# A graph layer on one core: keys' products moved to the edge steps, clears one per step, stores in pairs

**Profiler page.** The page is one execution under the profiler, slowest core; times in us unless marked ns, Lnnn a source line. Parts: engine busy times, 40 slices in busy tenths (PEclk is TensorE's granted clock), DMA queues, the critical chain, the costliest instruction groups (busy, mean ns, idle before and its releaser), DMA issues. The chain is left out here.

```text
span 1735.0 us, 26741 instructions
## 1 busy us (share of the span) xinstructions
PE 1146.9 (66%) x6583; PEld 868.1 (50%) x6583; DVE 1041.3 (60%) x2649; ACT 567.7 (33%) x1372; POOL 853.0 (49%) x881
## 2 busy tenths in 40 slices
PE   6968455555576767668667677576666766767871
PEld 4646233333455545556455555455545554545651
DVE  6745246447565655656657566565567565666657
ACT  4433222220332333423334233333333332333540
POOL 0600535535565556555565565555556556566000
PEclk8989667666887888878898888887988889888995
DMA  7566554434444444444444444444544444445204
GB/s 221 175 158 176 148 145 128 122 92 108 118 119 125 114 113 120 117 120 113 111 127 112 121 118 117 118 114 112 126 109 124 116 118 120 114 115 132 56 1 148
DMA packets 166018, 210.85 MB, mean 122 GB/s; under 512 B 51163, under 2 KB 130587, under 8 KB 165871
## 3 DMA queue, kind: packets, MB, share of 16 engines
q0 software_dynamic: 39984, 110.94, 25.3%
q1 hardware_dynamic: 125991, 99.41, 20.5%
HBM read 165.93 MB, written 44.30 MB: 121 GB/s over the span
## 5 line engine op out<-in xcount | busy, mean ns | idle before, releaser
L734 POOL DMA_INDIRECT ring<-feat_d,idx x832 | 817.7, 983 | 637.5 <-issue 479.7
L1623 PE MATMUL bank<-ring,hot 128*64 128x265 f32 x1664 | 320.8, 544 | 284.8 <-issue 156.5
L1623 PEld LDWEIGHTS bank<-ring,hot 128*64 128x64 f32 x1664 | 178.0, 193 | 411.1 <-issue 337.8
L1248 DVE TENSOR_TENSOR ring<-ring,bank 128x1024 f32<-128x1024 f32 x208 | 239.7, 1214 | 1.8 <-issue 1.4
L1651 PE MATMUL bank<-late,w_s 128*128 128x128 f32 x1568 | 213.5, 295 | 7.8 <-ACT late L1478 7.8
L1651 PEld LDWEIGHTS bank<-late,w_s 128*128 128x128 f32 x1568 | 208.1, 210 | 13.3 <-issue 5.8
L1602 PE MATMUL bank<-w_s,hT 128*128 128x256 f32 x784 | 188.5, 394 | 3.7 <-ACT hT L1485 3.7
L1438 ACT ACTIVATE bank<-diff 128x64 f32<-128x64 f32 x52 | 11.8, 228 | 501.2 <-DVE diff L1235 285.2
L1231 DVE TENSOR_TENSOR ring<-bank,lastT 128x64 f32<-128x64 f32 x52 | 11.7, 225 | 257.3 <-remote 230.8
L1602 PEld LDWEIGHTS bank<-w_s,hT 128*128 128x128 f32 x784 | 148.8, 195 | 23.4 <-ACT hT L1485 4.3
L1485 ACT ACTIVATE hT<-bank,b_s 128x128 f32<-128x128 f32 x392 | 109.2, 375 | 105.4 <-remote 103.8
(11 more groups left out here) (249 smaller groups left out, 1706.8 us busy)
## 6 DMA issues: line engine op xcount, KB each, us to landing
parts_d<-wout SPq DMA_DIRECT2D x208, 66.2 KB
ring<-feat_d,idx POOLq DMA_INDIRECT x832
lists<-dloc_d SPq DMA_DIRECT2D x104, 128.0 KB
parts_d<-hot SPq DMA_DIRECT2D x50, 265.0 KB
parts<-parts_d SPq DMA_DIRECT2D x49, 265.0 KB
xs<-in_x SPq DMA_DIRECT2D x74, 128.0 KB
feat_d<-parts SPq DMA_DIRECT2D x49, 130.0 KB, 2.8
big<-in_x SPq DMA_DIRECT2D x7, 896.0 KB, 10.9
```

Of the source, the lines that this page charges most:

```text
L734: pool.indirect_dma_start(out=ring[:, u * TI + q, 0:AW], out_offset=None, in_=feat_d, in_offset=bass.IndirectOffsetOnAxis(ap=idx[:, u, q:q ...
L1248: V.tensor_tensor(feats, feats, ex[:, g * TG:(g + 1) * TG, :].unsqueeze(3) .to_broadcast([P, TG, HEADS, HD]), ALU.mult).then_inc(S("scaled ...
L1623: mm = T.matmul(bank[2 + n][c * WIN:(c + 1) * WIN, 0:SW], hot[:, q, :], ring[:, u * TI + q, 0:SW], start=(j == 0), stop=(j == TG - 1))
```

**Timings so far.**

| | before |
|---|---|
| median of three runs | 1729.89 us |
| the profiled execution's own time | 1736.84 us |
| its span in the trace | 1735.0 us |
| busy PE / PEld / DVE / ACT / POOL | 66 / 50 / 60 / 33 / 49% |
| mean granted TensorE clock | 0.824 of full speed |
| HBM read / written | 165.93 / 44.30 MB |
| clears of partial sums: parts_d<-hot on SyncE's queue | x50, 265.0 KB each |
| stores of features: feat_d<-parts on SyncE's queue | x49, 130.0 KB each |

**Task.**

```python
xn = layernorm(x)
# graph attention
h = (xn @ W).reshape(-1, H, DOUT); a_src, a_dst = einsum(h, att_src), einsum(h, att_dst)
e = leaky_relu(a_src[src] + a_dst[dst], 0.2)
ex = exp(e - segment_max(e, dst)[dst])
out = segment_sum(ex / segment_sum(ex, dst)[dst] * h[src], dst) + bias      # then sigmoid
# linear attention with a gate
q, k, v = xn @ Wqkv
k = softmax(k, axis=nodes); context = einsum(k, v)
mix = einsum(q, context) * sigmoid(gelu(xn @ Wg1 + bg1) @ Wg2 + bg2) @ Wproj + bproj
x = x + sigmoid(out) + mix
# feed-forward for the top half by a router weight
x = x + x + scatter(sel, ffn(layernorm(x)[sel]) * w[sel]) ...
```

**Change tried.** The keys' products, their copies and their running maximum leave the first stage. 26 tiles of them come ahead of the steps, where the first twelve context tiles were, and 12 and 11 more at the ends of steps 0 and 1; the maximum over all nodes follows in step 1, and the context runs in steps 2 to 4 in chunks of 16, 16 and 17. In the first stage the features get four banks and four store slots instead of two, and go to memory two tiles at a time, as the gate activations do; its loops are unrolled. Nine of the 50 clears stay there, from a zero tile of their own, and each step then clears one more, at an address that GpSimd computes. The stores of the break list and of the target list go to ScalarE's DMA queue. In the steps' block, SyncE loads the lists, rows and breaks of step 0 ahead of the nodes that are read again.

```diff
+    CLEARED = 8
...
-                clear(NT)
-
-                def store(i, u):
-                    clear(i)
-                    sp.wait_ge(S("feat_made"), i + 1)
-                    sp.dma_start(feat_d[bass.ds(i * P, P), :], feat[:, u, 0:AW]).then_inc(S(f"feat_out{u}"), 16)
-                    if not known_below(i, 1):
-                        store_hidden(i - 1, 1 - u)
-
-                def store_hidden(i, u):
-                    sp.wait_ge(S("hidT_made"), i + 1)
-                    sp.dma_start(hid_d[bass.ds(i, 1), :, :].rearrange("a b c -> (a b) c"),
-                                 hidT[:, u, :]).then_inc(S(f"hid_out{u}"), 16)
+                for t in (NT, *range(CLEARED)):
+                    clear(t)
+
+                def store(p):
+                    n = min(2, NT - 2 * p)
+                    sp.wait_ge(S("feat_made"), 2 * p + n)
+                    sp.dma_start(feat_d[2 * p * P:(2 * p + n) * P, :].rearrange("(t p) c -> p t c", p=P),
+                                 feat_slot[:, 2 * (p % 2):2 * (p % 2) + n, 0:AW]).then_inc(S(f"feat_out{p % 2}"), 16)
+                    if p:
+                        store_hidden(p - 1)
+
+                def store_hidden(p):
+                    n = min(2, NT - 2 * p)
+                    sp.wait_ge(S("hidT_made"), 2 * p + n)
+                    sp.dma_start(hid_d[2 * p:2 * p + n, :, :].rearrange("t g p -> g t p"),
+                                 hid_slot[:, 2 * (p % 2):2 * (p % 2) + n, :]).then_inc(S(f"hid_out{p % 2}"), 16)
+
+                def stores(lo, hi):
+                    for p in range((lo + 1) // 2, (hi + 1) // 2):
+                        store(p)
...
-                sweep(sp, 0, STOPS[2], 2, 0, store)
-                sp.wait_ge(S("breaks_made"), 1)
-                for h in range(HEADS):
-                    sp.dma_start(brk_d[:, :, h, :], br_f.rearrange("k (g e) -> k g e", g=GI)).then_inc(S("lists_out"), 16)
-                sp.wait_ge(S("dloc_made"), 2)
-                sp.dma_start(dloc_d, dl_b).then_inc(S("lists_out"), 16)
-                store_targets(0)
-                sweep(sp, STOPS[2], TARGETS[2], 0, 0, store)
-                store_targets(1)
-                sweep(sp, TARGETS[2], NT, 0, 0, store)
-                store_hidden(NT - 1, (NT - 1) % 2)
-                store_targets(2)
+                for n in range(3):
+                    stores(TARGETS[n], TARGETS[n + 1])
+                    if n == 2:
+                        store_hidden(PAIRS - 1)
+                    store_targets(n)
                 for u in range(2):
-                    sp.wait_ge(S(f"feat_out{u}"), 16 * ((NT + 1 - u) // 2))
-                    sp.wait_ge(S(f"hid_out{u}"), 16 * ((NT + 1 - u) // 2))
+                    sp.wait_ge(S(f"feat_out{u}"), 16 * ((PAIRS + 1 - u) // 2))
+                    sp.wait_ge(S(f"hid_out{u}"), 16 * ((PAIRS + 1 - u) // 2))
...
+                def evacuate(i):
+                    products = bank[2 + i % 4]
                     dve.wait_ge(S("feat_done"), i + 1)
-                    if not known_below(i, 2):
-                        dve.wait_ge(S(f"feat_out{u}"), 8 * (i - u))
-                    V.tensor_scalar(feat[:, u, 0:AW], bank[2 + u][:, 0:AW], rstd[:, bass.ds(i, 1)], None, ALU.mult
+                    if i >= 4:
+                        dve.wait_ge(S(f"feat_out{i // 2 % 2}"), 16 * (i // 4))
+                    V.tensor_scalar(feat_slot[:, i % 4, 0:AW], products[:, 0:AW], rstd[:, i:i + 1], None, ALU.mult
                                     ).then_inc(S("feat_made"), 1)
-                    V.tensor_scalar(adst_s[:, bass.ds(i, 1), :].rearrange("p a h -> p (a h)"), bank[2 + u][:, AW:AW + HEADS],
-                                    rstd[:, bass.ds(i, 1)], None, ALU.mult).then_inc(S("adst_made"), 1)
-                    if not known_below(i, 2):
+                    V.tensor_scalar(adst_s[:, i, :], products[:, AW:AW + HEADS], rstd[:, i:i + 1], None, ALU.mult
+                                    ).then_inc(S("adst_made"), 1)
+                    if i >= 2:
                         dve.wait_ge(S("hid_made"), i - 1)
-                    V.scalar_tensor_tensor(sc[:, u, 0:GH], bank[2 + u][:, gate_cols], rstd2[:, bass.ds(i, 1)],
+                    V.scalar_tensor_tensor(sc[:, i % 2, 0:GH], products[:, gate_cols], rstd2[:, i:i + 1],
                                            b1row[:, :], ALU.mult, ALU.add).then_inc(S("hid_asked"), 1)
-                    if not known_below(i, 1):
-                        maximum(i - 1)
-
-                def maximum(i):
-
-                    dve.wait_ge(S("keys_kept"), i + 1)
-                    if not known_below(i, 1):
-                        dve.wait_ge(S("key_max"), i)
-                    V.tensor_tensor(rmax, rmax, big[:, bass.ds(i, 1), :].rearrange("p a c -> p (a c)"),
-                                    ALU.max).then_inc(S("key_max"), 1)
+
+                def evacuations(lo, hi):
+                    for i in range(lo, hi):
+                        evacuate(i)
...
+                act.wait_ge(S("breaks_made"), 1)
+                for h in range(HEADS):
+                    act.dma_start(brk_d[:, :, h, :], br_f.rearrange("k (g e) -> k g e", g=GI)).then_inc(S("lists_out"), 16)
+                act.wait_ge(S("dloc_made"), 2)
+                act.dma_start(dloc_d, dl_b).then_inc(S("lists_out"), 16)
+                bodies(STOPS[3], NT)
...
                 def products(i, u):
-                    if not known_below(i, 2):
-                        pe.wait_ge(S("hid_asked"), i - 1)
+                    if i >= 4:
+                        pe.wait_ge(S("hid_asked"), i - 3)
                     tile = xnT[:, i, :]
                     for t in range(CT):
-                        mm = T.matmul(bank[2 + u][:, 0:WA], tile[:, t * P:(t + 1) * P], wa_s[:, t, :],
+                        mm = T.matmul(bank[2 + i % 4][:, 0:WA], tile[:, t * P:(t + 1) * P], wa_s[:, t, :],
                                       start=(t == 0), stop=(t == CT - 1))
                     mm.then_inc(S("feat_done"), 1)
-                    if not known_below(i, 2):
-                        pe.wait_ge(S("keys_kept"), i - 1)
-                    for t in range(CT):
-                        mm = T.matmul(bank[4 + u][:, 0:C], tile[:, t * P:(t + 1) * P], wk_s[:, t, :],
-                                      start=(t == 0), stop=(t == CT - 1))
-                    mm.then_inc(S("keys_done"), 1)
                     if not known_below(i, 1):
                         hidden(i - 1, 1 - u)
...
-        CHUNKS = [(0, 12)] + [(n, n + 4) for n in range(12, 44, 4)] + [(44, NT)]
-
-        def CONTEXT(f):
-
-            def two(k, u):
-                for n in range(2 * k + 1, min(2 * k + 3, len(CHUNKS))):
-                    f(n, u)
-
-            return 0, 5, two
-
+        KEY_CHUNKS = [(0, 26), (26, 38), (38, NT)]
+        KEYS = lambda f: (0, 2, lambda k, u: f(k + 1, u))
+        MAXIMUM = lambda f: (1, 2, f)
+        CHUNKS = [(0, 16), (16, 32), (32, NT)]
+        LOAD_MIXER = lambda f: (2, 3, f)
+        CLEARS = lambda f: (0, NI - 2 - NI % 2, f)
+
+        CONTEXT = lambda f: (2, 5, f)
...
+                def load_mixer(k, u):
+                    sp.wait_ge(S("keys_done"), NT)
+                    sp.dma_start(wq_s, Wqkv.rearrange("(t p) n -> p t n", p=P)[:, :, 0:C]).then_inc(S("wqv_in"), 16)
+                    sp.dma_start(feat[:, :, 0:C], Wqkv.rearrange("(t p) n -> p t n", p=P)[:, :, 2 * C:3 * C]
+                                 ).then_inc(S("wqv_in"), 16)
+                    for o, i in later:
+                        sp.dma_start(o, i).then_inc(S("ffn_in"), 16)
+
+                def clear(k, u):
+                    first = nc.values_load_multi_w_load_instructions(
+                        clear_i[0:1, bass.ds(k + CLEARED, 1)], engines=[mybir.EngineType.SP], min_val=0, max_val=NT * P,
+                        skip_runtime_bounds_check_because="multiples of a tile made on the chip")[1]
+                    sp.wait_ge(S("idx_made"), 2)
+                    sp.wait_ge(S("zeros_out"), 16 * (k + CLEARED + 2))
+                    sp.dma_start(parts_d[:, bass.ds(first[0], P), :].rearrange("n p c -> p n c"),
+                                 zero[:, 0:SW].unsqueeze(1).to_broadcast([P, 2, SW])).then_inc(S("zeros_out"), 16)
+
+                prefetch_lists(0, 0)
+                prefetch_rows(0, 0)
+                prefetch_breaks(0, 0)
                 for i in range(4):
                     load_again(i, i)
-                prefetch_lists(0, 0)
-                sweep(sp, 4, CHUNKS[0][1], 0, 0, load_again, n=4)
-                prefetch_rows(0, 0)
-                prefetch_breaks(0, 0)
-                sweep(sp, CHUNKS[0][1], CHUNKS[0][1] + 4, 0, 0, load_again, n=4)
-                sp.dma_start(wq_s, Wqkv.rearrange("(t p) n -> p t n", p=P)[:, :, 0:C]).then_inc(S("wqv_in"), 16)
-                sp.dma_start(feat[:, :, 0:C], Wqkv.rearrange("(t p) n -> p t n", p=P)[:, :, 2 * C:3 * C]
```

(178 more changed lines are left out.)

27 lines of the change are left out of this document (14 added, 13 removed).

**Predicted.** TensorE was taken to have most work in the first stage, with DMA behind it where it stops. The terms -52 - 19 - 3 + 50 + 5 = -19 us gave 1711 us, range 1684 to 1738.

**Outcome.** Slower: a run takes 2.6% more time than it did.

The changed kernel takes 1772.18 us (median of 10 runs, 1766.18 to 1777.95) where the kernel before takes 1726.57 us (1724.04 to 1737.72): a ratio of 1.0257, 95% interval 1.0232 to 1.0283. It is 2.6% slower. The span of the profiled execution goes from 1735.0 to 1768.5 us, +33.5 us; that execution took 1770.54 us, against 1736.84 before.

What follows compares the result with a forecast made beforehand.

Steps and rivals of the forecast that it cites:

- The first stage, 52 us to be saved: Up to about 188 us: taking out the keys' products, 1.06 us a tile for 49 tiles, saves 52 us.
- The time ahead of step 0, 19 us to be saved: From 189 to about 238 us: 26 key tiles at 1.15 us replace twelve context tiles, 30 us instead of 49.
- Steps 0 and 1, 3 us to be saved: 12 and 11 key tiles replace eight context tiles each: 4 us less a step, less 5 us for the maximum's chain.
- Steps 2 to 4, 50 us to be paid: 16 or 17 context tiles instead of eight: 25 more at 2.3 us are 58 us, taken as 50 for longer chunks.
- The clears in the steps, 5 us to be paid: Clears now in the steps share DMA engines that are 45% busy there; 5 us in all.
- The way to the other side: VectorE's waits hold context tiles at 2.7 us (+18 us); 23 key tiles in the steps take twice 1.06 us (+22 us): 1751 us.

**Why the prediction was wrong.**

The forecast was 1711 us, with 1738 as the upper end; 1772.18 us was measured. The main cause: taking the keys' products out of the first stage, which also pushes the context from the time ahead of the steps and steps 0 to 4 into steps 2 to 4. With that undone (and with it the features' two extra banks and the later load of the mixer's weights), and the single clears, the stores in pairs, ScalarE's list stores and the early loads kept, the kernel took 1708.02 us, a ratio of 0.9893 (0.9821 to 0.9966) to the kernel before, where the whole change has 1.0257. In spans that is 58.7 us: the move saves 29.8 us in the first stage, and costs 10.6 us between the first gather and step 0, 70.9 us in steps 0 to 4 and 7 us behind. Two steps of the sum failed, the time ahead of step 0 by 33 us and steps 0 and 1 by 23 us.

- **The first stage, 52 us to be saved.** It gave 45.2, but in another way. The 52 us are 1.06 us for each of 49 key tiles, the busy time of their group. The move of the keys was worth 29.8 us, 0.61 us a tile. The busy times of neighbouring groups overlap: where TensorE doesn't wait, a tile comes every 2.08 us with the keys and every 1.30 us without, so that a key tile takes 0.78 us of TensorE's time, some 38 us for 49 (an estimate from the two paces). Part of that was lost again without the keys: from 60 us on, TensorE's wait for ScalarE ahead of the gate's transposes was 13.6 us instead of 8.2, and at 100:120 its granted clock was 0.76 instead of 1.00. The other 15.4 us came with the keys still in place, from the rest of the change: the features' evacuation waited for TensorE alone (34.1 of 34.2 us), where 47.0 us had been for stores, and TensorE's wait ahead of the transposes fell from 21.9 to 8.2 us.

- **The time ahead of step 0, 19 us to be saved.** This step failed: the stretch grew from 45.4 to 59.4 us. The 26 key tiles were priced at 1.15 us each, by a busy time, and the idle TensorE at 200:220 was taken for room. It was no room. While 24 gathers are issued in one go, ScalarE has gaps of 7.4, 10.1 and 7.1 us between copies that take 0.56 us themselves, and tiles there wait like the context tiles before them, where gaps of 10.4 and 7.6 us lie in the same burst. With the gathers held until the tiles were done, the 26 tiles took 26.4 us with no gap over 0.84 us. So the price of a tile was right and the free time was not there. Holding the gathers gained nothing in all (1773.72 us): step 0's chain then waited 20.4 us for its own rows and started only 5.7 us earlier, and eight gathers fell beside step 0's key tiles, with a gap of 5.3 us there. The Trainium skill's page "SBUF — State Buffer", section "Who interferes with whom", says that DMA does not contend with a compute engine; the copies' unchanged 0.56 us agree, and the lost time lies between instructions.

- **Steps 0 and 1, 3 us to be saved.** This step failed too: they went from 64.6 to 84.7 us. Eight context tiles were valued at 2.3 us each, busy plus idle, 12 and 11 key tiles at 1.15 us, and the maximum at 5 us (by these prices some 5 us would be saved, not 3). With all key tiles and the maximum ahead of the steps, and no tile in steps 0 and 1, these take 26.7 and 17.0 us. By that the 16 context tiles that stood there before cost some 20.9 us (64.6 - 43.7), 1.3 us each and not 2.3: much of the idle time in their rows was the step's own. The 23 key tiles and the maximum cost 41.0 us (84.7 - 43.7) and not 31. Steps 0 to 4 together lose 36.7 us against the changed kernel when these tiles leave them, and the time ahead of step 0's chain grows by 27.2: tiles at the end of a step are not hidden, they lie in line with its chain.

- **Steps 2 to 4, 50 us to be paid.** 43.8 us were measured, which is near by luck. The sum counted 25 context tiles more, as if each step had held eight before; step 4 held five, so 28 came in, and at 2.3 us each they would be 65 us. They cost 1.6 us each. 8.8 us of the 43.8 belong to the weights that SyncE loads ahead of the nodes that are read again, as the interval of step 2 shows when the two change places (43.0 us instead of 51.8); the three steps then take 36.5 us more than before, 1.3 us a tile, as in steps 0 and 1. In the total time that was not resolved.

- **The clears in the steps, 5 us to be paid.** From step 5's chain to step 51's it took 1221.1 us against 1220.5. They cost nothing that can be seen.

The way to the other side that the prediction named, context tiles at 2.7 us and key tiles at twice their busy time (1751 us), was not it: the 12 key tiles of step 0 took 13.9 us once they ran, 1.15 us each, as priced.

Why engines stand still in a burst isn't settled. That code or loops are fetched late was the nearest guess, and with the loops written out the gaps were 24.2 us as before. The Trainium skill's page "Runtime: NRT & Kernel Launch", section "Instruction fetch mechanics", says that a taken branch out of the loaded window stops the engine until the target is fetched; this trace doesn't bear that out as the cause here. Whether code without branches is fetched late in a burst was not tested. In step 0 the gap is no wait for TensorE either: with the gathers held back, TensorE had ended step 0's sums at 204.8 us, and ScalarE, which waits for nothing else there, copied them at 214.5 us; TensorE itself had issue gaps of up to 2.6 us between its next products.

**What to carry to other kernels.**

The busy times of an engine's groups overlap, and waits come up where work is taken out, so a piece of work can be worth less than its busy time (here 0.61 us for 1.06 us of TensorE). Both the place it leaves and the place it goes to have to be priced by an interval with and without such work, not by busy time or by the engine's idle share. Idle time in a burst of gathers was no room here. When a change has several parts, undo the largest first: here the rest was worth 1.1% (0.3 to 1.8%).

**What the runs showed of the hardware.**

- While GpSimd issued 24 indirect gathers, one per 1.25 us, ScalarE's copies kept their 0.56 us, but waits between them grew by 7 to 10 us at a time; without gathers the same 26 tiles had no gap over 0.84 us. TensorE's products of one tile took 2.08 us after such a gap, at a granted clock of 0.50, and 1.01 us in the 26 tiles without gaps, at 0.93. With the gathers held back, a new gap of 5.30 us came up among step 0's key tiles, beside eight of the gathers.
- One clear of 265 KB per step raised the DMA share of the steps from 0.45 to 0.50 and left the steps' intervals as they were.
